# Splitting the last batch's attention by tile, with the first tile routed beside the last units

### What does this kernel compute?

```python
x = x + tanh(g_xattn[1]) * _L1_xattn_ref(_layernorm(x), ctx_1024, mask, Wq, Wk, Wv, Wo)
x = x + tanh(g_ffn[1]) * _L1_ffn_ref(_layernorm(x), gate_w, w_gate, w_up, w_down)

# cross-attention: 16 heads of 128; softmax over the 256 context tokens of the batch
scores = einsum('bhtd,bhsd->bhts', q, k) / scale
out = einsum('bhts,bhsd->bhtd', softmax(where(mask, scores, -inf)), v) @ Wo

# experts: E = 64, K = 8 of them per token, at most C = 128 records each
top_w, top_i = top_k(softmax(x2 @ gate_w.T), K)
pos = sum(cumsum(onehot, axis=0) * onehot, axis=-1) - 1     # over all tokens, in order
xg = zeros((E * C + 1, d)).at[safe_loc].set(x2[tok])[:E * C].reshape(E, C, d)
h = silu(xg @ w_gate) * (xg @ w_up)
y = (h @ w_down).reshape(E * C, d)
out = zeros((T, d)).at[tok].add(y[loc] * flat_w[:, None])
```

### What does the change do?

In the last batch a unit holds two heads for one tile in place of one head for two tiles: units 0 to 7 do the first tile, 8 to 15 the second. The output products of the second tile go to bank `Y`, which the earlier layer has done with. The first tile is added, normed, routed and stored at steps 94 to 97, beside the last units, two of the routing's stages in each step; the second tile follows at 102 to 105 in the same way. `SUMS` changes from loads of 2, 2, 2, 1, 1 tiles to loads of 1, 2, 2, 2, 1.

```diff
-ROUTE = (NS, NS + 10, A0 + 3 * NH + 4, A0 + NU + 4)
-LAST = ROUTE[-1] + 11
+ROUTE = (NS, NS + 10, A0 + 3 * NH + 4)
+TAIL = (A0 + NU - NH // 2 + 4, A0 + NU + 4)
+LAST = TAIL[-1] + 4
-SUMS = ((0, 2), (2, 4), (4, 6), (6, 7), (7, 8))
+SUMS = ((0, 1), (1, 3), (3, 5), (5, 7), (7, 8))
...
+        def tail_at(k, half):
+            return [(h, 2 * (k - first) + half) for h, first in enumerate(TAIL) if 0 <= k - first <= 3]
+
+        def unit(t):
+            b, i = t // NH, t % NH
+            if b < NB - 1:
+                return b, ((i, 0), (i, 1))
+            return b, ((2 * (i % 8), i // 8), (2 * (i % 8) + 1, i // 8))
+
+        def ao_place(b, a):
+            return (Y if b == NB - 1 and a else AO)[:, 0:DM] if b == NB - 1 else AO[:, a * DM:(a + 1) * DM]
...
 # GpSimd, at the start of a step
+                for h, at in tail_at(k, 0):
+                    if at == 0:
+                        rstd4(NB - 1 + h)
+                    if at == 6:
+                        dispatch(NB - 1, h, range(TOPK))
...
 # ScalarE: rexp at stage 2 (after exps), rT_evac at stage 1 (end of the step)
 # TensorE, q_proj
+                    for n, (h, a) in enumerate(parts):
+                        for c in range(ND):
+                            ins = mm(Q_PS[:, n * P:(n + 1) * P], mabs[:, h, c], xT[b % 2][:, c, a * P:(a + 1) * P],
+                                     c == 0, c == 1)
 # TensorE, att_out
+                if b == NB - 1 and t % NH == rounds:
+                    pe.wait_ge(yz_done, NB)
+                for n, (h, a) in enumerate(parts):
+                    ins = mm(ao_place(b, a), attT[t % 2][:, n * P:(n + 1) * P], nabs[:, h],
+                             t % rounds == 0 and n == 0, t % rounds == rounds - 1, skip_group_check=True)
 # TensorE: logits at stage 2 (before att_out), r_turn at 1 and positions at 5 (end of the step)
...
 # VectorE
+            def x3_tile(a):
+                b = NB - 1
+                dve.wait_ge(ao_ps, NU - NH // 2 * (1 - a))
+                dve.scalar_tensor_tensor(out=xres[:, 2 * b + a, :], in0=ao_place(b, a), scalar=tgv[:, b:b + 1],
+                                         in1=xres[:, 2 * b + a, :], op0=ALU.mult, op1=ALU.add).then_inc(x3_done, 1)
...
+                for h, at in tail_at(k, 0):
+                    if at == 0:
+                        x3_tile(h)
+                        stats4(NB - 1, (h,))
...
+                for h, at in tail_at(k, 0):
+                    if at == 2:
+                        rmax(NB - 1, h)
+                    if at == 4:
+                        one_hot(NB - 1, h)
+                    if at == 6:
+                        place(NB - 1, h)
+                        slots(NB - 1, h)
...
+                for h, at in tail_at(k, 1):
+                    if at == 1:
+                        norm4(NB - 1, (h,))
+                    if at == 3:
+                        choose(NB - 1, h)
```

More of the change, by code:

```diff
@@ L600, in mlp, with rstd4 @@
                     pool.tensor_tensor(rsf, rsf, nhalf[:, 0:2], ALU.pow).then_inc(rstd3_done, 1)
-            def rstd4(b):
-                pool.wait_ge(st4_done, b + 1)
+            def rstd4(n):
+                pool.wait_ge(st4_done, n + 1)
                 link(pool.tensor_scalar(rmv[:, :, 2], rmv[:, :, 1], EPS, None, ALU.add))
@@ L854, in _ @@
                     exps(t)
+                for h, at in tail_at(k, 0):
+                    if at == 2:
+                        rexp(NB - 1, h)
                 b, hop = hop_at(k, 1)
@@ L894, in _ @@
                             load_heads(act, j + 2)
+                for h, at in tail_at(k, 1):
+                    if at == 1:
+                        rT_evac(NB - 1, h)
                 for b, at in route_at(k):
@@ L1133, in q_proj @@
             def q_proj(t):
-                b, h = t // NH, t % NH
+                b, parts = unit(t)
                 if t == 0:
@@ L1138, in q_proj @@
                 wait(pe, q_sb, t)
-                for c in range(ND):
-                    ins = mm(Q_PS, mabs[:, h, c], xT[b % 2][:, c], c == 0, c == 1)
+                if b < NB - 1:
+                    for c in range(ND):
+                        ins = mm(Q_PS, mabs[:, parts[0][0], c], xT[b % 2][:, c], c == 0, c == 1)
+                else:
+                    for n, (h, a) in enumerate(parts):
+                        for c in range(ND):
+                            ins = mm(Q_PS[:, n * P:(n + 1) * P], mabs[:, h, c], xT[b % 2][:, c, a * P:(a + 1) * P],
+                                     c == 0, c == 1)
                 ins.then_inc(q_ps, 1)
@@ L1173, in att_out @@
             def att_out(t):
-                b, h = t // NH, t % NH
+                b, parts = unit(t)
                 pe.wait_ge(att_sb, t + 1)
-                if h == 0:
+                if t % NH == 0:
                     wait(pe, x3_done, b)
-                for a in range(2):
-                    ins = mm(AO[:, a * DM:(a + 1) * DM], attT[t % 2][:, a * P:(a + 1) * P], nabs[:, h],
-                             h == 0 and a == 0, h == NH - 1, skip_group_check=True)
+                rounds = NH if b < NB - 1 else NH // 2
+                if b == NB - 1 and t % NH == rounds:
[3 more added lines that the diff above has]
+                             t % rounds == 0 and n == 0, t % rounds == rounds - 1, skip_group_check=True)
                 ins.then_inc(ao_ps, 1)
@@ L1186, in r_turn @@
                 wait(pe, rexp_done, k)
-                if h == 0:
+                if h == 0 or b == NB - 1:
                     wait(pe, pos_used, k)
@@ L1205, in positions @@
                 pe.wait_ge(cum_done, k + 1)
-                if h == 0:
+                if h == 0 and b < NB - 1:
                     pe.wait_ge(rexp_done, k + 2)
@@ L1226, in _ @@
                     y_add(k - 2)
+                for h, at in tail_at(k, 0):
+                    if at == 2:
+                        logits(NB - 1, h)
                 if 0 <= t - 4 < NU:
@@ L1253, in _ @@
                     wq_turn(j) if k % 2 else absorb(j)
+                for h, at in tail_at(k, 1):
+                    if at == 1:
+                        r_turn(NB - 1, h)
+                    if at == 5:
+                        positions(NB - 1, h)
                 for b, at in route_at(k):
@@ L1539, in x3, with stats4, norm4 @@
                                          op1=ALU.add).then_inc(x3_done, 1)
-            def stats4(b):
-                dve.wait_ge(x3_done, b + 1)
-                for h in range(2):
+            def x3_tile(a):
[3 more added lines that the diff above has]
+                                         in1=xres[:, 2 * b + a, :], op0=ALU.mult, op1=ALU.add).then_inc(x3_done, 1)
+            def stats4(b, tiles):
+                dve.wait_ge(x3_done, b + tiles[0] + 1)
+                for h in tiles:
                     ins = dve.bn_stats(rst[:, h], xres[:, 2 * b + h, :])
                 link(ins)
-                for h in range(2):
+                for h in tiles:
                     ins = dve.bn_aggr(rmv[:, h, 0:2], rst[:, h])
                 ins.then_inc(st4_done, 1)
-            def norm4(b):
-                dve.wait_ge(rstd4_done, b + 1)
+            def norm4(b, tiles):
+                dve.wait_ge(rstd4_done, b + tiles[0] + 1)
                 wait(dve, dispatched[b % 2], 16 * 2 * TOPK * (b // 2))
-                for h in range(2):
+                for h in tiles:
                     k = 2 * b + h
@@ L1608, in _ @@
                 t = k - A0
-                if t >= NH + 4 and (t - 4) % NH == 0 and (t - 4) // NH <= NB:
+                if t >= NH + 4 and (t - 4) % NH == 0 and (t - 4) // NH < NB:
                     x3((t - 4) // NH - 1)
+                for h, at in tail_at(k, 0):
+                    if at == 0:
+                        x3_tile(h)
+                        stats4(NB - 1, (h,))
                 if 0 <= t - 1 < NU:
@@ L1649, in _ @@
                     dve.memset(cum, 0.0).then_inc(cum_done, 1)
+                for h, at in tail_at(k, 1):
+                    if at == 1:
+                        norm4(NB - 1, (h,))
+                    if at == 3:
+                        choose(NB - 1, h)
                 for b, at in route_at(k):
                     if at == 0:
-                        stats4(b)
+                        stats4(b, (0, 1))
                     if at == 1:
-                        norm4(b)
+                        norm4(b, (0, 1))
                     if at in (2, 4):
@@ L1703, in _ @@
                 y = yall[:, t]
-                dve.wait_ge(yk_ld[t // 2 if t < 6 else t - 3], 16)
+                dve.wait_ge(yk_ld[(t + 1) // 2], 16)
                 link(dve.tensor_tensor(y[:, 0:4 * DM], y[:, 0:4 * DM], y[:, 4 * DM:8 * DM], ALU.add))
```

### What did one profiled run look like?

The page is one execution under the profiler, slowest core; times in us unless marked ns, Lnnn a source line. Parts: engine busy times, 40 slices in busy tenths (PEclk is TensorE's granted clock), DMA queues, the critical chain, the costliest instruction groups (busy, mean ns, idle before and its releaser), DMA issues. The chain is left out here.

```text
span 671.8 us, 10672 instructions
## 1 busy us (share of the span) xinstructions
PE 530.5 (79%) x2588; PEld 401.7 (60%) x2596; DVE 449.8 (67%) x1389; ACT 364.7 (54%) x992; POOL 282.8 (42%) x287
## 2 busy tenths in 40 slices
PE   4976687777999999999978989989730799999600
PEld 4432163445777787787866877877520688888500
DVE  3665977677878888776666474564260388888648
ACT  2788775644869667765545845655310355555300
POOL 1133544435666456543057036017027165555600
PEclk9786599988899999999999899999955799999955
DMA  7221666645523212102952029103193357897395
GB/s 243 67 66 36 171 190 201 183 160 160 162 95 95 82 38 96 69 2 66 310 162 68 1 82 364 64 8 111 43 272 112 104 169 241 270 298 232 104 367 195
DMA packets 88601, 96.72 MB, mean 144 GB/s; under 512 B 7234, under 2 KB 80602, under 8 KB 87530
## 3 DMA queue, kind: packets, MB, share of 16 engines
q1 hardware_dynamic: 77498, 75.66, 37.1%
q0 software_dynamic: 6144, 17.34, 7.1%
q10 hardware_dynamic: 4912, 3.17, 1.6%
HBM read 60.20 MB, written 35.78 MB: 143 GB/s over the span
## 5 line engine op out<-in xcount | busy, mean ns | idle before, releaser
L925 PE MATMUL ps<-big 128*128 128x256 f32 (+5 forms) x1792 | 440.6, 385 | 60.0 <-ACT big L827 23.8
L925 PEld LDWEIGHTS ps<-big 128*128 128x128 f32 (+2 forms) x1800 | 300.0, 183 | 155.5 <-ACT big L827 32.4
L577 POOL TENSOR_TENSOR big<-big 128x512 f32<-128x512 f32 x64 | 86.7, 1355 | 140.1 <-DVE big L1415 115.8
L612 POOL DMA_INDIRECT dispatched<-big x64 | 62.6, 979 | 80.2 <-DVE big L1605 45.0
L821 ACT ACTIVATE big<-big 128x256 f32<-128x256 f32 x128 | 57.9, 500 | 60.3 <-DVE big L1534 59.9
L636 POOL DMA_INDIRECT expert_out<-big x64 | 61.4, 959 | 55.9 <-issue 40.5
L1523 DVE CUSTOM_DVE_ANT_0 big<-ps,big 128x256 f32<-128x256 f32 x128 | 49.0, 420 | 49.8 <-PE ps L925 47.0
L810 ACT ACTIVATE big<-big 128x256 f32<-128x256 f32 x128 | 63.3, 499 | 1.9 <-DVE big L1523 1.7
L728 ACT ACTIVATE big<-big 128x255 f32<-128x255 f32 x128 | 56.9, 498 | 1.6 <-issue 0.8
L905 ACT ACTIVATE big<-ps 128x256 f32<-128x256 f32 x64 | 24.6, 384 | 49.1 <-PE ps L1267 48.8
L816 ACT ACTIVATE big<-ps 128x256 f32<-128x256 f32 x64 | 24.3, 379 | 41.5 <-PE ps L925 41.4
(11 more groups left out here) (198 smaller groups left out, 644.9 us busy)
## 6 DMA issues: line engine op xcount, KB each, us to landing
dispatched<-initrec SPq DMA_DIRECT2D x8, 1092.0 KB, 8.8
big<-dispatched SPq DMA_DIRECT2D x32, 273.0 KB
big<-state_rows SPq DMA_DIRECT2D x16, 512.0 KB, 5.4
expert_out<-zeros SPq DMA_DIRECT2D x8, 1024.0 KB, 7.6
big<-in_L_ffn_w_gate SPq DMA_DIRECT2D x32, 256.0 KB, 3.7
big<-in_L_ffn_w_up SPq DMA_DIRECT2D x32, 256.0 KB, 4.2
big<-in_L_ffn_w_down SPq DMA_DIRECT2D x32, 256.0 KB, 4.1
big<-expert_out SPq DMA_DIRECT2D x3, 2048.0 KB, 12.6
```

Of the source, the lines that this page charges most:

```text
L577: pool.tensor_tensor(place, hst[s % 2], c_row(s), ALU.mult).then_inc(prod_done, 1)
L612: pool.indirect_dma_start(xg_dram, bass.IndirectOffsetOnAxis(loc[:, (2 * b + h) % 4, i:i + 1], 0), rec[:, (2 * b + h) % 4, :], None).then_ ...
L925: mm = lambda o, a, b, s, e, **k: pe.matmul(o, a, b, start=s, stop=e, **k)
```

### How fast was the old version?

| | |
|---|---|
| median of three runs | 673.81 us (671.57 to 674.06) |
| profiled execution | 673.57 us, span 671.8 us |
| TensorE busy | 530.5 us (79%) |
| VectorE busy | 449.8 us (67%) |
| ScalarE busy | 364.7 us (54%) |
| GpSimd busy | 282.8 us (42%) |
| DMA | 96.72 MB, mean 144 GB/s |

### What was predicted before the run?

TensorE was taken to pace attention until the last unit, then to wait for routing and storing, a 37.0 us tail. 673.8 - 11.6 + 4.8 + 3 - 0.5 = 669.5 us, given as 669, range 663 to 675.

### What happened to the run time?

New time over old: 0.9881, so faster.

The changed kernel takes 664.25 us (median of 14 runs, 663.12 to 672.01) against 673.37 us before (14 runs, 671.44 to 675.84): ratio 0.9881, 95% interval 0.9854 to 0.9908. The profiled execution took 664.02 us, with a span of 662.3 us.

A forecast was written before the change was run, and what follows sets the result against it.

The forecast's parts named there:

- The tail: After the last unit, 37.0 us of routing and stores: eight stores fewer save 10.1 us, routing 13.9 for 15.4; gain 11.6.
- The narrow records: Last batch's projections, eight records of 128 columns for four of 256: 0.3 us more per unit, 4.8 us for 16.
- The strongest case for a slower kernel: Narrow records cost as much as wide: 16 units grow 14.5 us, kernel takes 679 us; slower by over 0.5% given 0.09.
- The routing beside the units: First tile's routing in four unit steps, two stages each, puts waits between engines into TensorE-limited units: estimated 3 us.
- GpSimd in time: The first tile's stores should be over when the second tile needs GpSimd; no size given.
- The final sum: One-tile first load starts VectorE's sums 2.3 us sooner, but it idles for the next loads; the end moves 0.5 us.

The follow-up runs named there:

- the trace of 670.95 us: Profiled execution of the changed kernel with the first tile's eight stores issued after the last unit, under the second tile's routing; median 667.74 us, ratio 0.9882.

### Why was the prediction right on the direction and the range, and what it mis-sized?

**The main cause.** The kernel gained 9 us (673.37 to 664.25, ratio 0.9881) because eight of the sixteen indirect stores that stood between the last attention unit and the experts' first load no longer stand there. With the first tile's eight stores held back until the second tile was routed, and all else as in the changed kernel, the time was 674.69 us, ratio 1.0009: the gain was gone, and the stretch from the last residual add to the experts' first load grew from 24.63 to 34.98 us. The forecast had this mechanism, and 664.25 us lies inside its range of 663 to 675, near the lower end; the gain was about twice the 4.8 us that it gave.

**The tail: right.** The forecast took 10.1 us of stores and 1.5 us of routing off it, 11.6 in all. The stretch went from 37.01 to 24.63 us, 12.4. Eight stores fewer are 10.2 of it (1.27 us from one to the next on average); the routing ahead of the first store is 13.2 us for one tile in place of 15.4 for two interleaved, 2.2 where 1.5 was estimated. The last store to the load is 2.53 us in both kernels. The Trainium skill, "DMA: Bandwidth & Descriptors", Anatomy of one DMA, gives about 2.0 us a transfer as fixed and says that most of it is the wait for the write's receipt; the traces agree with that size behind the last store, 2.53 us from its issue to the load, and they show it once, while the stores before it follow each other at 1.26 to 1.37 us.

**The narrow records: the term that failed.** The forecast priced the split projection at 0.3 us a unit, 4.8 us for 16 units, since it took 0.15 us for a record of 128 columns from the turns. In the units eight such records take 1.06 us where four of 256 columns took 1.03. With all 64 projections of the old kernel split the turns of a late unit start 3.93 us apart instead of 3.89, the last batch's units take 0.25 us more, and the time is 674.17 us against 673.52, ratio 1.0007 (0.9987 to 1.0026). Split in the last 16 units alone, with nothing routed early, the kernel took 676.70 us against 673.13, ratio 1.0039 (1.0010 to 1.0068), but its trace has only 0.24 us more from batch 2's residual add to the last one. The longer executions are those with a mean granted clock of 0.888 to 0.896 in place of 0.90; why there were more of them stays open, and the test on four times as many units shows that it is not the records' own time. The strongest case for a slower kernel, narrow records at the price of wide ones and 679 us, fell with the term. The Trainium skill, "TensorE: Matmul & The Clock Gate", Back-to-back issue gap, has 134 cycles for 128 columns and 262 for 256 for a single matmul by itself, about half, but 81 ns for 128 and 131 ns for 512 columns in a stream of weight loads and matmuls, which is not in proportion. The records here are such a stream, in fp32, and yet a narrow one takes about half of a wide one: eight in 1.06 us to four in 1.03.

**The routing beside the units: mechanism right, size low.** The forecast had 3 us for waits between engines in four unit steps. From the step where the routing begins to the last residual add it is 28.49 us instead of 24.22, 4.3 more. Two steps carry most of it (a third adds 1.05 us and one gives 0.65 back): the one in which the choice of the top 8 stands ahead of a unit's reciprocal on VectorE (+2.06 us), and the one in which placing and slots stand ahead of a copy that TensorE needs (+1.82 us). That VectorE had room on average did not help, since the routing's work stands ahead of the unit's in its program and ran first. Whether routing the first tile one stage a step would cost less was not tried.

**GpSimd in time: right.** The first tile's last store was issued at 487.26 us and ended at 488.22; the second tile's norm needed GpSimd at 489.31.

**The final sum: mechanism right.** The forecast said that the sum would start 2.3 us earlier, then wait for the next load, and end 0.5 us earlier. It started 5.0 us after the issue in place of 8.1, waited 2.04 us, and that stretch ended 0.92 us earlier. Its 2.85 us of VectorE for a tile, which it gave without a row, is what the trace before has (sums start at 646.90 and 649.75). With the old load sizes put back alone the kernel took 664.55 us, and the stretch was 32.8 us against 32.1.

**The sum.** Forecast: -11.6 + 4.8 + 3 - 0.5 = -4.3, so 669 us. The terms' measured sizes: -12.4 for the tail, 0.2 for the records (in the eight steps before the routing begins), +4.3 and -0.9, which make -8.8; the rest of the 9.5 us between the two traces is in stretches that the change doesn't touch. The forecast lay 4.8 us above the measured median. The price of the narrow records is 4.6 of that and the tail 0.8; the routing beside the units, 1.3 us too cheap, offset a part, and without that luck the forecast would have been further off.

### What carries over to other kernels?

Where a batch's last stage ends in a serial chain of stores, split the producer so that half the stores are issued early; here it was enough that they lay under other work that the storing engine was not needed for: under the second half's routing the stretch up to the experts' first load was 24.95 us, and 24.63 with the stores beside the units. Routing the first half beside the units is not free (4.3 us here) and has to be set against the stores. Splitting a matmul's moving columns costs little when the records' time goes with the columns, as it did here; price such a split from records of the same kind between steady neighbours, not from transposes. When stages are folded into a busy loop, look at what stands behind them in each engine's program, not at its busy share.

### What did the runs show that was not expected?

- A projection of eight fp32 records of 128 columns took the time of four of 256, though it loads weights twice as often: 0.25 us more for the 16 units of a batch.
- After a wait of 2.4 us for ScalarE the granted clock stayed at 2.4 GHz in one execution (eight records in 1.99 us) and fell in two others, of kernels that differ only in when the stores go (3.59 us). Such a fall costs 1.6 us. In the trace of 670.95 us batch 2's residual add already came 5 us later than in the changed kernel's (425.08 against 420.04), and its granted clock from 360 to 380 us was 0.83 against 0.91; the rest was not followed up.
- The time of one and the same kernel goes with the mean granted clock of the execution. Eleven executions of the changed kernel had 0.907 to 0.913 and took 663.12 to 666.74 us; three had 0.897 to 0.900 and took 669.93 to 672.01.
- Halving the first load of the final sum moved VectorE's start by 3.1 us and the end by 0.9, as the next load of two tiles landed 2.0 us after VectorE was ready for it.
